# Eight products that compute s, spread between warm-up products, in a modulated-convolution and expert kernel

## The chip, the cores and the metric

The kernel runs on one Trainium2 chip, on all 8 of its cores; each core computes 8 of the 64 samples, and the cores exchange nothing. A core has the engines TensorE (PE), VectorE (DVE), ScalarE (ACT), GpSimd (POOL) and SyncE (SP, which issues the transfers here). The time is the device time of the slowest core, in microseconds (us).

## The reference

The input x is 64 samples of 64 channels by 1024. Two parts are computed one behind the other, and x is added at the end.

```
for i, typ in enumerate(('same', 'upsample', 'same', 'downsample')):
    s = style @ mod_w[i].T + mod_b[i]              # per sample and input channel
    weight = SCALE * w[i] * s[:, None, :, None]
    demod = rsqrt(sum(weight**2 over input channels and taps) + EPS)
    out = conv_or_blur(out, weight * demod) + b[i]
base = einsum('bth,oh->bto', out, W_up)            # 1024 x 1024
delta = the rank-8 product of the expert that the gate picks, per row
x + base + delta
```

So each sample has convolution weights of its own, which follow from its style vector: s first, then demod from s, then the scaled weights.

## The kernel before, in words

A core takes its 8 samples as four pairs (batches) i = 0 to 3, with a = 0 or 1 for the sample in a pair. For each pair four stages follow on TensorE: H (the first convolution, into the banks h0B and h1B), Q and R (the folded weights of the later three convolutions, bank qrB), Y (the product of R and H, bank yB), then the turn of Y (bank tB) and the large product with W_up (banks f0B, f1B, f2B, line 1347). The first pair is computed in plain fp32 on tables of its own, because the split tables of the other pairs aren't ready yet. No planner is at work: each engine's program is a list written by hand, and engines wait for each other on semaphores. Every engine works through its list in order, so a wait holds up all that stands behind it.

A product in fp32 is two MATMUL instructions in the trace; "instructions" below are those.

What stands around the change, on TensorE (lines 1368 to 1381), in order:

- `modulate_x` (line 1150): five warm-up products (`keep_busy`, line 1148, a 128x128 product of a tile of ones into f2B, which nobody reads), then the two narrow products that give s of the first layer for all 8 samples (line 1155, 8 columns each, into f1B).
- `modulate` (line 1158): eight narrow products, two for each of the four layers (line 1161, into f0B), a signal s_psum, then eight warm-up products, 16 instructions.
- `demod` (line 1166): waits for s_ready (the squares of s, from DVE) and w2_ready (the squared weights, from DVE and ACT), and makes the sums under the root (line 1171, 16 columns each).
- `first_h(a, f)` (line 1209): half f of H of sample a of the first pair, two products of 256 columns (line 1215). It waits for h_tab0_ready, the table of the first convolution scaled by s, which ACT writes (line 527) for each sample, and for that sample's x.
- `edge_h` (line 1175): the border columns (line 1179, 80 columns), which wait for POOL's xs_edge (line 375).
- `first_q` (line 1219): the first product of Q (line 1223), which waits for t0_ready, a table scaled with demod.

The list of DVE (lines 1016 to 1030) begins `sum_s()`, `scale_s0()`, `square_s()`, `square_w()`, `blur_v1()`, `sum_w()`, `blur_v3()`, `h_sum_table()`, `h_table_lo()`, `variances()`. The first of them, `sum_s` (line 899), waits for s_psum. `scale_s0` (line 895) waits for s0_psum and makes the s of the first layer, s0, from which ACT scales the table of H. `variances` (line 922) reads what `demod` made; from it come the root (ACT, line 548), its inverse, the scales E1 to E3, and the tables T0 that `first_q` reads (lines 558 and 961).

The list of ACT (lines 591 to 606) begins `seed_v1()`, `square_w()`, `seed_v3()`, `first_h_table(0)`, `copy_sums()` (line 532), `h_table_hi()`, `first_h_table(1)`, `fill_r_table(0)`, `root()`, `fill_t_table()`, `seed_v1n()`, `fill_r_table(1)`, `first_t()`, `h_from_psum(0, 0)`.

POOL's `tensor_tensor` on line 375 waits for the transfer of edge_in and for s0. SP's list of loads is not tied to TensorE's until line 339.

Of the kernel before, what the change touches and what calls it, by code (L numbers as in the profile page):

```python
# [20 lines left out]
def adaln_ffn_kernel(  # L21
# [35 lines left out]


    B, _, T = x.shape
    D = P  # L60
    ER = E * R
# [28 lines left out]
    with ctx:  # L90
# [1053 lines left out]
        def _(pe):  # L1144
            def keep_busy(n, bank=fB[2]):

                for _ in range(n):
                    pe.matmul(bank[:, 0:P], warm[:], warm[:], start=True, stop=True)  # L1148

            def modulate_x():  # L1150
                pe.wait_ge(warm_ready, 1)
                keep_busy(5)
                pe.wait_ge(l_mod, 16)
                for e in range(2):
                    mm = pe.matmul(s0P[C * e:C * e + C, :], modwT[:, 0:C], condT, start=True, stop=True, skip_group_check=True)
                mm.then_inc(s0_psum, 1)

            def modulate():
                for i in range(L):
                    for e in range(2):  # L1160
                        mm = pe.matmul(sP[C * e:C * e + C, B * i:B * i + B], modwT[:, C * i:C * i + C], condT, start=True, stop=True,
                                       skip_group_check=True)
                mm.then_inc(s_psum, 1)
                keep_busy(8)

            def demod():
                pe.wait_ge(s_ready, 1)
                pe.wait_ge(w2_ready, 1)

                for i in range(L // 2):  # L1170
                    mm = pe.matmul(dP.rearrange("p (h i b) -> p i h b", h=2, b=B)[:, i], w2_sum[:, i, :, :].rearrange("c a o -> c (a o)"),
                                   s_sq[:, i, :, :], start=True, stop=True)
                mm.then_inc(d_psum, 1)

            def edge_h():
                pe.wait_ge(xs_edge_ready, 1)
                ends = xs_edge[:].rearrange("c (s t) b -> c s t b", s=EDGES)
                for k in range(K):
                    mm = pe.matmul(heP, w_edge[:, 2 * k:2 * k + 2, :].rearrange("c a o -> c (a o)"), ends[:, :, k:k + 5, :], start=(k == 0), stop=(k == K - 1))
                mm.then_inc(he_psum, 1)  # L1180
# [28 lines left out]
            def first_h(a, f):  # L1209
                pe.wait_ge(h_tab0_ready, a + 1)  # L1210
                pe.wait_ge(x0_landed[a], 16)
                even, odd, next_even = X[:, 0, a, N:2 * N], X[:, 0, a, 2 * N + 2:3 * N + 2], X[:, 0, a, N + 1:2 * N + 1]
                xs = ((even, odd), (odd, next_even))[f]
                for t in range(2):
                    mm = pe.matmul(hB[a][:, N * f:N * f + N], h_tab0[:, a, t, :], xs[t], start=(t == 0), stop=(t == 1))  # L1215
                if f:
                    mm.then_inc(h_psum, 1)

            def first_q(a):
                pe.wait_ge(l_q_tab, 16)  # L1220
                pe.wait_ge(t0_ready[a], 1)
                for t in range(2):
                    mm = pe.matmul(qr_cols(0, a)[:, C * t:C * t + 3 * C], q_tab32[:, P * t:P * t + P], T0[:, a, :], start=(t == 0), stop=(t == 1),
                                   skip_group_check=True)
                mm.then_inc(q0_psum, 1)
# [141 lines left out]

            modulate_x()
            modulate()
            demod()  # L1370
            first_h(0, 0)
            first_h(0, 1)
            edge_h()
            first_h(1, 0)
            first_q(0)
            first_q(1)
            first_r(0)
# [156 lines left out]
```

## Time and profile before

| what | value |
|---|---|
| median of 3 runs | 113.87 us (113.72 to 115.2) |
| the profiled execution, own time | 113.6 us |
| its span, slowest core (core 5) | 111.8 us |
| spans of the 8 cores | 110.8 to 111.8 us |
| PE busy (core 5) | 107.8 us, 96% of the span |
| DVE busy | 81.6 us, 73% |
| ACT busy | 61.5 us, 55% |

The span runs from the first instruction to the last of a core; some 1.8 us of the execution's own time lie outside it. In a row of the timeline the first number is the start in us from the span's start, the second the time until the last of the merged instructions ends; "x16" counts instructions. The chain of waits is followed back from the last instruction: each piece begins where the one before it in the chain ended, so for products in a pipeline its rows are counted from end to end, and a group's time divided by its count is the step from one product to the next. PEclk is the TensorE clock granted by the profile's record, 1.00 being 2.4 GHz.

### The profile page before, as it was taken

The page shows a single profiled execution, that of the slowest core. Times are in us where ns is not written, and L with a number is a line of the kernel's source. Part 1 is how long each engine was busy: PE and PEld are TensorE (multiplying, and loading weights), DVE is VectorE, ACT ScalarE, POOL GpSimd, SP SyncE. Part 2 cuts the span into 40 slices and gives each one's busy share as a digit, 9 for nine tenths or more (in the row PEclk, how much of TensorE's full clock was granted, in tenths as well). Part 3 has the DMA queues.
Part 4 walks back from the last instruction along what each step waited for, and adds up shares of the span by engine and source line. Part 5 has one row for each costly group of instructions (what it writes and reads, how often), then busy time and mean ns, then how long its engine had stood idle before and what let it go on. Part 6 is the DMA issues. An engine that isn't in the chain of part 4 may idle for free.

```text
span 111.8 us, 1980 instructions; the slowest of 8 cores (110.8 to 111.8 us)
## 1 busy us (share of the span) xinstructions
PE 107.8 (96%) x719; PEld 103.6 (93%) x719; DVE 81.6 (73%) x190; ACT 61.5 (55%) x113; POOL 4.7 (4%) x26
## 2 busy tenths in 40 slices
PE   6999999999999999999999999999999999999990
PEld 6998878999999999999999999999999998999980
DVE  3296579899959999899799979799993943512301
ACT  5477589799399995865259535835924322200000
POOL 5001000000200000030000001000000000000000
PEclk9999999999999999999999999999999999999999
DMA  3899999718939000000008300000005600084021
GB/s 88 172 264 308 313 317 303 270 22 302 264 104 286 21 0 0 0 0 0 6 10 233 132 0 6 0 0 0 3 6 207 169 0 0 0 204 171 15 108 70
DMA packets 4185, 12.23 MB, mean 109 GB/s; under 512 B 432, under 2 KB 1072, under 8 KB 4176
## 3 DMA queue, kind: packets, MB, share of 16 engines
q1 hardware_dynamic: 4176, 12.10, 35.4%
q8 instruction: 6, 0.10, 0.3%
q14 instruction: 3, 0.02, 0.1%
HBM read 10.00 MB, written 2.10 MB: 108 GB/s over the span
## 4 chain that ended last, share of the span: by engine, by line
PE 96%; DVE 1%; issue 0%
PE f2B L1347 15%; PE f1B L1347 15%; PE f0B L1347 12%; PE yB L1320 8%; PE f2B L1148 6%; PE qrB L1306 5%; PE tB L1333 3%; PE yB L1244 3%; PE f1B L1244 3%; PE qrB L1294 3%; PE h0B L1215 2%; PE h1B L1320 2%; PE h0B L1320 2%; PE h1B L1215 2%; PE h0B L1281 1%; PE h1B L1281 1%
## 5 line engine op out<-in xcount | busy, mean ns | idle before, releaser
L1347 PE MATMUL f1B<-WT,YT 128*128 128x384 f32 x96 | 18.5, 339 | 0.0
L1347 PE MATMUL f2B<-WT,YT 128*128 128x384 f32 x96 | 18.4, 338 | 0.0
L1347 PEld LDWEIGHTS f2B<-WT,YT 128*128 128x128 f32 x96 | 16.5, 188 | 0.1
L1347 PEld LDWEIGHTS f1B<-WT,YT 128*128 128x128 f32 x96 | 16.5, 188 | 0.1
L1347 PE MATMUL f0B<-WT,YT 128*128 128x292 f32 x96 | 14.1, 298 | 0.0
L1347 PEld LDWEIGHTS f0B<-WT,YT 128*128 128x128 f32 x96 | 13.3, 188 | 0.2 <-issue 0.2
L1320 PE MATMUL yB<-G,RR 128*128 128x256 f32 x72 | 9.6, 282 | 0.0
L497 ACT ACTIVATE YT<-tB 128x512 fp32r<-128x512 f32 x8 | 4.7, 593 | 7.8 <-PE tB L1333 7.8
L1320 PEld LDWEIGHTS yB<-G,RR 128*128 128x128 f32 x72 | 9.0, 189 | 0.0
L795 DVE SCALAR_TENSOR_TENSOR Y<-yB,d_all,mid 128x510 f32<-128x510 f32 x6 | 4.5, 748 | 5.6 <-PE yB L1320 5.5
L801 DVE TENSOR_TENSOR YT<-tB,YT 128x512 fp32r<-128x512 f32 x8 | 5.5, 688 | 2.6 <-ACT YT L497 2.6
L1148 PE MATMUL f2B<-warm 128*128 128x128 f32 x26 | 6.3, 433 | 1.1 <-DVE warm L708 1.1
L806 DVE TENSOR_TENSOR WT<-stage,WT 128x584 fp32r<-128x584 f32 (+1 forms) x8 | 6.7, 858 | 0.1
L1148 PEld LDWEIGHTS f2B<-warm 128*128 128x128 f32 x26 | 5.7, 330 | 1.1 <-DVE warm L708 1.1
L456 ACT ACTIVATE G<-H 128x771 fp32r<-128x771 f32 x6 | 5.1, 846 | 2.4 <-DVE H L759 2.3
L1306 PE MATMUL qrB<-Q,stat 128*128 128x256 f32 x45 | 6.1, 286 | 0.0
L764 DVE TENSOR_TENSOR G<-H,G 128x771 fp32r<-128x771 f32 x6 | 5.7, 956 | 0.1
L502 ACT ACTIVATE zT<-tB 96x128 fp32r<-96x128 f32 x4 | 1.1, 274 | 8.6 <-PE tB L1354 8.6
L788 DVE TENSOR_TENSOR RR<-R,RR 128x768 fp32r<-128x768 f32 x6 | 5.7, 952 | 0.0
L1306 PEld LDWEIGHTS qrB<-Q,stat 128*128 128x128 f32 x45 | 5.5, 188 | 0.0
L473 ACT ACTIVATE RR<-R 128x768 fp32r<-128x768 f32 x6 | 5.0, 838 | 0.8 <-DVE R L783 0.8
L382 POOL COPY Y<-y_fix 128x2 f32<-128x2 f32 x6 | 2.7, 442 | 61.6 <-PE tB L1333 61.6
(189 smaller groups left out, 205.2 us busy)
## 6 DMA issues: line engine op xcount, KB each, us to landing
rows<-x SPq DMA_DIRECT2D x4, 512.0 KB, 5.2
X<-x_pairs SPq DMA_DIRECT2D x3, 514.0 KB, 6.4
rows<-ffn_w SPq DMA_DIRECT2D x2, 768.0 KB, 13.0
stage<-ffn_w SPq DMA_DIRECT2D x2, 768.0 KB, 10.3
out<-rows SPq DMA_DIRECT2D x3, 512.0 KB, 4.0
stage<-ffn_w SPq DMA_DIRECT2D x2, 584.0 KB, 8.3
X<-x_first SPq DMA_DIRECT2D x2, 257.0 KB, 5.4
stage<-lora_b SPq DMA_DIRECT2D x1, 384.0 KB, 5.6
```

What stands on the lines that cost most here:

```text
L456: nc.scalar.activation(G[:, a, HI, :, 0:N + 1], h_planes(a), ACT.Copy).then_inc(h_hi, 1)
L473: nc.scalar.activation(RR[:, a, HI, :], R32[:, a, :], ACT.Copy).then_inc(r_hi, 1)
L497: nc.scalar.activation(YT[:, i % 2, HI, :, C * a:C * a + C], tB[:, :].rearrange("p (c o) -> p c o", o=C), ACT.Copy).then_inc(yt_hi, 1)
L764: nc.vector.tensor_tensor(G[:, a, LO, :, 0:N + 1], h_planes(a), G[:, a, HI, :, 0:N + 1].bitcast(F32), ALU.subtract).then_inc(h_lo, 1)
L788: nc.vector.tensor_tensor(RR[:, a, LO, :], R32[:, a, :], RR[:, a, HI, :].bitcast(F32), ALU.subtract).then_inc(r_lo, 1)
L801: nc.vector.tensor_tensor(yt[:, LO, :, :], tB[:, :].rearrange("p (c o) -> p c o", o=C), yt[:, HI, :, :].bitcast(F32), ALU.subtract).then_i ...
L806: nc.vector.tensor_tensor(ffn_part(LO, r, c0, c0 + 2), ffn_raw(r, c0, c0 + 2), ffn_part(HI, r, c0, c0 + 2).bitcast(F32), ALU.subtract).the ...
L1148: pe.matmul(bank[:, 0:P], warm[:], warm[:], start=True, stop=True)
L1244: mm = pe.matmul(y0B[a][:, N * f:N * f + N], R32[:, a, P * (3 - t):P * (4 - t)], h, start=(t == 0), stop=(t == 3))
L1306: mm = pe.matmul(dst[:, :, C * r:C * r + 2 * C], stat[:, w, R_TAB + t, :], Q[:, :, m, :].rearrange("p a (j f c) -> p f a j c", f=2, c=C)[: ...
L1320: mm = pe.matmul(dst, RR[:, a, w, P * taps[t]:P * taps[t] + P], G[:, a, m, g, t:t + N], start=(n == 0 and t == 0), stop=(n == 2 and t == 1))
L1347: mm = pe.matmul(fB[r][:, 0:n], YT[:, j % 2, w, c, :], WT[:, m, c, n0:n0 + n], start=(k == 0), stop=(k == FP - 1))
```

## The change

The eight narrow products of `modulate` are no longer one block in front of eight warm-up products. Each layer's pair is followed by two warm-up products, except the last pair, which is followed by none; so there are six warm-up products instead of eight, and all of them stand ahead of the signal s_psum. Behind that, the first half of H of sample (0, 0) stands ahead of `demod`, its second half behind it, and `edge_h` moves behind the first half of H of sample 1. No other engine's list changes.

```diff
@@ modulate
                     for e in range(2):
                         mm = pe.matmul(sP[C * e:C * e + C, B * i:B * i + B], modwT[:, C * i:C * i + C], condT, start=True, stop=True,
                                        skip_group_check=True)
+                    if i < L - 1:
+                        keep_busy(2)
                 mm.then_inc(s_psum, 1)
-                keep_busy(8)
@@ the order of the list
             modulate_x()
             modulate()
+            first_h(0, 0)
             demod()
-            first_h(0, 0)
             first_h(0, 1)
+            first_h(1, 0)
             edge_h()
-            first_h(1, 0)
             first_q(0)
```

## Rows read from the trace of the kernel before

**Rows 1.** The page: the chain's shares of the span, by engine.
```profile
PE 96%; DVE 1%; issue 0%
```
**Rows 2.** Cores: span and mean granted clock.
```profile
core 2: 110.8 us, clock 0.997
...
core 5: 111.8 us, clock 1.000
```
**Rows 3.** Timeline of PE: first instructions of Q, on core 2, then core 5.
```profile
12.45 0.81 PE L1223 MATMUL qrB<-T,hq_tab 128*128 128x192 f32 x4
...
13.49 0.81 PE L1223 MATMUL qrB<-T,hq_tab 128*128 128x192 f32 x4
```
**Rows 4.** Chain of waits, core 5: start, time, engine, bank, line, count.
```profile
3.88 0.85 PE f0B L1161 x16
4.73 3.71 PE f2B L1148 x16
8.45 0.67 PE f0B L1171 x4
9.11 2.66 PE h0B L1215 x8
11.77 0.82 PE tB L1179 x6
12.59 1.06 PE h1B L1215 x4
13.65 0.65 PE qrB L1223 x4
```
**Rows 5.** The same, core 5, inside warm-up products, then inside H.
```profile
5.25 2.77 PE f2B L1148 x13
...
9.72 0.43 PE h0B L1215
```
**Rows 6.** Timeline of PE, core 5: warm-up, first H product; then core 3.
```profile
4.66 3.78 PE L1148 MATMUL f2B<-warm 128*128 128x128 f32 x16
...
8.95 0.77 PE L1215 MATMUL h0B<-X,h_tab 128*128 128x256 f32 x1
...
4.66 3.31 PE L1148 MATMUL f2B<-warm 128*128 128x128 f32 x16
7.82 0.52 PE L1171 MATMUL f0B<-s_sq,w_sum 128*128 128x16 f32 x4
```
**Rows 7.** Chain of waits, H of sample 0 on core 0, then core 2.
```profile
9.32 2.09 PE h0B L1215 x8
...
8.90 1.82 PE h0B L1215 x8
```
**Rows 8.** A stretch, core 5: us, PE, PEld, DVE, ACT, POOL busy, PEclk, DMA, GB/s.
```profile
4.70:8.20 3.50, 3.50 (x18) 3.50 (x17) 3.27 (x12) 2.63 (x8) 0.00 (x0) 1.00 0.90 250
```
**Rows 9.** Timeline of DVE, core 5.
```profile
4.78 0.19 DVE L899 TENSOR_TENSOR s_all<-f0B,mod 128x32 f32<-128x32 f32 x1 [2.63 <-PE f0B L1161]
5.00 0.23 DVE L895 TENSOR_SCALAR s<-f1B,mod 128x8 f32<-128x8 f32 x1
...
8.02 0.42 DVE L1002 TENSOR_TENSOR stat<-hq_tab,stat 128x256 fp32r<-128x256 f32 x1
9.15 0.19 DVE L922 TENSOR_SCALAR var<-f0B 128x32 f32<-128x32 f32 x1 [0.72 <-PE f0B L1171]
```
**Rows 10.** Timeline of ACT, core 5.
```profile
5.96 0.51 ACT L527 ACTIVATE h_tab<-hq_tab,s 128x256 f32<-128x256 f32 x1
7.27 0.31 ACT L532 ACTIVATE w_sum<-w_sum 128x128 f32<-128x128 f32 x1 [0.81 <-DVE w_sum L918]
...
7.79 0.49 ACT L527 ACTIVATE h_tab<-hq_tab,s 128x256 f32<-128x256 f32 x1
...
11.35 0.45 ACT L558 ACTIVATE T<-t_const,E 128x192 f32<-128x192 f32 x1
```
**Rows 11.** Timeline of POOL, core 5.
```profile
10.29 0.38 POOL L375 TENSOR_TENSOR xs_edge<-edge_in,s 64x96 f32<-64x96 f32 x1 [7.89 <-DMA edge_in<-conv_edge]
```

## The prediction

> **What bounds the kernel now.** I read the chain of waits first. It is TensorE nearly alone [rows 1], and its pieces at the start of the list follow each other without a gap [rows 4]. So time that TensorE gains or loses there should show in full at the end. The cores check this: the first product of Q starts at 12.45 us on core 2 and at 13.49 us on core 5 [rows 3], and the spans are 110.8 and 111.8 us [rows 2]. From that product on both take 98.3 us. The question is therefore a single one: when does `first_q` start on the slowest core, now 13.49 us?
>
> Next the steps inside the chain's pieces. A warm-up instruction takes 0.213 us (2.77 us by 13) and an H instruction 0.43 us on core 5 [rows 5]; later H instructions of the same shape take about 0.216 us (1.06 us for 4, of which some 0.2 us is the change from narrow to wide products) [rows 4]. That is a factor of two, the two levels 1.2 and 2.4 GHz. The granted-clock column says 1.00 already in the slow stretch [rows 8], so here only the steps show the level. Core 3 gets through its 16 warm-up instructions in 3.31 us instead of 3.78 us [rows 6]: 0.47 us less, at 0.10 us each the last 4 or 5 of them, so it rose at about 7.4 us. Core 5 needed 2.66 us for its 8 H instructions [rows 4], core 0 2.09 us and core 2 1.82 us [rows 7]. With 0.19 us for the change from narrow to wide, core 2 ran them all at 0.216 us (1.9) and core 5 three to four at 0.43 us, so core 5 rose at about 10.7 us. The clock rises between 7.4 and 10.7 us, differently on each core, never inside the narrow block, and always after at least 2.7 us of wide products behind it (7.4 less 4.66). The latest core is the slowest.
>
> Last the lists of DVE and ACT. The first waiting step on DVE is `sum_s`. It starts at 4.78 us, having waited 2.63 us for all of s, and only then comes s0 at 5.00 us [rows 9]. ACT makes the first H table from s0 at 5.96 us [rows 10].
>
> **The change, step by step (core 5).**
>
> *s comes later.* Before, the block ended at 4.73 us, where the warm-up piece begins [rows 4]. Now 3 x 4 warm-up instructions stand inside it: 12 x 0.213 = 2.56 us [rows 5]. Each return from narrow to wide costs more than a step: the first warm-up product ends at 5.25 us, 0.52 us after the last narrow one [rows 4, 5], so 0.3 us above 0.213. Three of these are 0.9 us. No row shows narrow products between wide ones three times over, so I bound this: 0 at the least (the overhead hidden), 0.9 us at the most, less a little for narrow products that end right behind a wide one. I take 0.8 us, since the one such place that the trace has costs 0.3. s then ends at about 4.73 + 2.56 + 0.8 = 8.1 us, 3.3 us later.
>
> *What is queued behind it.* On DVE all of it: s0 follows `sum_s`, so it ends at 5.23 + 3.3 = 8.53 us instead of 5.23 us [rows 9]. That s0's own two products still end early doesn't help. ACT starts the H table then, at 8.55 us, and ends it at 9.1 us (0.51 us [rows 10]). The two removed warm-up products, 4 x 0.213 = 0.85 us, are no gain: TensorE has nothing else until H and stands idle from 8.1 to 9.1 us.
>
> *H, first half.* Four instructions at the low clock: 0.77 us for the first [rows 6], 3 x 0.43 behind it, to 11.2 us. `demod` wants w2, whose last step ends at 7.58 us now (7.27 + 0.31 [rows 10]) and 3.3 us later 10.9 us; H covers that. The 0.67 us of `demod` [rows 4] end at 11.85 us, against 9.11 us before.
>
> *The chain of demod.* DVE gets to `variances` behind the table at 8.02 + 0.42 us [rows 9], which moves to 11.74 us; with `demod` at 11.85 us it starts at about 11.9 us, 2.7 us late. The T0 table, ended at 11.80 us before [rows 10], is then ready at 14.5 us. Before, TensorE had it 1.7 us early; now it may be the wait at `first_q`.
>
> *H, second half and sample 1.* At the low clock 0.19 + 4 x 0.43 = 1.9 us, to 13.75 us, then 4 x 0.43 to 15.45 us. The table of sample 1 moves from 8.28 us [rows 10] to 11.6 us and is not waited for. `edge_h` takes 0.82 us at the high clock [rows 4]; at the low one about 6 x 0.21 = 1.3 us, by the step of `demod`. It moves no wait into the path: POOL's input is there at 10.7 us [rows 11], held by its transfer and not by s0 at 8.53 us. What reads it on DVE comes nearer to `first_q` by one H half, which costs nothing as long as the first R products don't need it.
>
> *The clock.* Before, it rose 2.7 to 6.0 us behind the start of the long wide block at 4.66 us. Now no such block stands before H: pieces of 0.85 us, narrow products and fill between them, then a us of idleness. I let the same delays count from 9.1 us: the rise falls between 11.8 and 15.1 us, and the slowest of eight cores is at the late end, 15.1 us. Then H of sample 1 ends at 15.3 us, `edge_h` at 16.1 us, and the first four instructions of Q (0.2 us for the change to wide, 4 x 0.162 us) at 16.95 us. Before they ended at 14.30 us [rows 4]. The difference is +2.65 us.
>
> The Trainium skill ("TensorE: Matmul & The Clock Gate", Part 1, The HAM clock gate) says "the default state is throttled, and activity releases the throttle", which speaks against putting idle time where the clock has yet to rise. The trace agrees as far as it goes: no core rose before 7.4 us.
>
> *The sum.* The profiled execution has 113.6 us, so 116.25 us; the median shown is 113.87 us, 0.27 us above it. I predict the median: 116.5 us, rounded down to 116.4 us, as part of the return cost may hide.
>
> **The rivals.**
>
> *A: the clock rises early after all; not slower.* Wide pieces fill about two thirds of the new stretch, and no block of narrow products is left. If this makes every core rise by about 5 us, the last two groups cost half, s ends at 6.8 us (2.1 us late), H starts at 7.9 us, `demod` ends at 10.1 us, T0 is ready at 13.2 us, H and `edge_h` end at 12.7 us. Q's four end at 14.0 us, against 14.30 us: 113.6 us. It decides if the slowest of the eight cores rises before some 6 us. Against it: the first 2.4 us of wide products did not suffice on any core, and one core out of eight is enough to spoil it. Chance 0.09.
>
> *B: the clock costs little, DVE's chain is the bound.* If all cores rise by 11.8 us, H and `edge_h` end by 14.5 us, T0 at 14.5 us holds `first_q`, and Q's four end at 14.5 + 0.33 + 0.49 = 15.3 us: +1.0 us, 114.9 us. For it: cores 3 and 2 rose at once in their block. Against it: core 5 did not. Chance 0.15. The Trainium skill's same part holds the ramp penalty to under 1% of a typical span; as an estimate from that page this would be at most 1.1 us in all, and the time would come out at B's or below.
>
> *C: the returns to wide are free.* s ends 0.8 us earlier, and so does all that hangs on it: +1.85 us, 115.7 us. Against it: the 0.3 us at 5.25 us. Chance 0.14.
>
> *D: the clock stays low up to Q.* `edge_h` ends at 16.8 us and Q's first instructions partly run low: +3.4 us, 117.3 us. Part of the forecast's upper side, chance 0.07.
>
> **How the numbers follow.** Forecast with the sum above, 115.9 to 117.0 us: 0.55. The range 114.7 to 117.3 us takes in B, C and D and leaves out A and what I haven't thought of. The 2% at which a change can be told from none is 2.3 us, so the bound is 116.15 us. Slower by more: most of the forecast (0.45), D (0.07), little of C (0.02), together 0.54. Faster by over 2% would need 2.3 us, more than any case gives: 0.02. Same: 0.44.
>
> **What would show it.** DVE's s_all near 8.1 us instead of 4.78 us, with a wait of 5.9 us for f0B; the first H instruction at about 9.1 us with some 1 us of TensorE idle ahead of it, released by ACT's table on line 527; `variances` near 11.9 us; on the slowest core H instructions of 0.43 us until about 15 us; the first Q product near 16.1 us, and 98.3 us from there to the end. The prediction is wrong if s_all comes before 7 us, if `first_q` waits for T0 on the slowest core (B), or if the span behind the first Q product differs from 98.3 us, for then lateness is given back or added later on.

## The result, and the profile after

The changed kernel takes 119.75 us (119.49 to 130.06) against 113.8 us for the kernel before, a ratio of 1.0479 with a 95% interval of 1.0391 to 1.0568. It is slower, as forecast, but by 5.9 us instead of 2.5 us, and outside the range that ended at 117.3 us. One of its four runs, the 130.06 us, fell in a slower state of the chip, in which the four cores of one die have a granted clock of 0.81 to 0.87; the ratio leaves it out, and the median of the other three is 119.56 us. The profiled execution took 119.93 us.

The cores of the changed kernel, span and mean granted clock:

```profile
core 2: 117.8 us, clock 0.997
...
core 6: 118.2 us, clock 0.999
core 7: 115.3 us, clock 0.998
```

Before, the spans lay within 1 us of each other, 110.8 to 111.8 us [rows 2]. Now they run from 115.3 to 118.2 us: a loss of some 4 us that all cores share, and up to 3 us more on three of them (cores 2, 4 and 6; core 4 has 117.5 us).

The chain of waits of core 6, the slowest, in the changed kernel (start, time, engine, bank, line, count), which answers to [rows 4]:

```profile
4.08 0.21 PE f0B L1161 x4
4.29 1.15 PE f2B L1148 x4
5.45 0.32 PE f0B L1161 x4
...
8.39 0.34 PE f0B L1161 x4
...
8.76 0.20 DVE s_all L899
...
8.99 0.24 DVE s L895
...
9.25 0.52 ACT h_tab L527
...
9.81 2.07 PE h0B L1216 x4
...
11.89 1.01 PE f0B L1172 x4
12.90 1.89 PE h0B L1216 x4
14.79 1.71 PE h1B L1216 x4
16.50 1.50 PE tB L1180 x6
17.99 1.58 PE qrB L1224 x4
19.57 1.28 PE f0B L1224 x4
...
20.85 1.71 PE qrB L1232 x10
22.56 0.81 PE tB L1188 x6
```

What was TensorE alone now leads through DVE and ACT: all of s (`s_all`), then s0, then the H table, and only then the first H product at 9.81 us. From there every piece runs at the low step. The four instructions for sample 1 take 1.71 us (1.06 us in [rows 4]), `edge_h` 1.50 us (0.82), the two pieces of Q 1.58 and 1.28 us; the first Q piece before took 0.65 us. R takes 1.71 us where core 5 of before took 1.27 us; behind it the border product at 22.56 us has its high-clock time. So this core got the high clock at about 22 us. Core 7 of the same execution, same view:

```profile
14.40 1.69 PE h1B L1216 x4
16.09 0.82 PE tB L1180 x6
```

There it rose at about 16 us, the moment `edge_h` began. The eight cores fall into two groups: five rise at 16 to 17 us, cores 2, 4 and 6 at 21 to 22 us. Up to 16 us cores 6 and 7 do the same products, 0.2 to 0.4 us apart.

The waits on DVE and TensorE of core 6, in the timeline of the changed kernel, answer to [rows 9, 10]:

```profile
8.76 0.19 DVE L899 TENSOR_TENSOR s_all<-f0B,mod 128x32 f32<-128x32 f32 x1 [6.61 <-PE f0B L1161]
...
9.81 2.07 PE L1216 MATMUL h0B<-X,h_tab 128*128 128x256 f32 x4 [1.09 <-ACT h_tab L527]
...
15.13 0.45 ACT L558 ACTIVATE T<-t_const,E 128x192 f32<-128x192 f32 x1
...
17.93 1.65 PE L1224 MATMUL qrB<-T,hq_tab 128*128 128x192 f32 x4
```

DVE waits 6.61 us for s, TensorE 1.09 us for ACT's table. T0 ends at 15.58 us; `first_q` doesn't wait for it here, since TensorE itself gets there at 17.93 us only.

The account against core 5 of before: the first Q product starts 4.44 us later (17.93 against 13.49 us [rows 3]), and from there to the end it is 100.2 us instead of 98.3 us, because Q and the first R still run at the low clock. Together 6.3 us, the difference of the spans (118.2 less 111.8 is 6.4).

### The profile page after: what moved, and what is told of

Same layout as the page of the kernel before. It is cut to its first block, busy times and chain, and to the rows that moved or that the text cites. A ratio compares the mean times of both kernels' runs of the same rounds, so it can differ in the third digit from the quotient of the medians.

```text
span 118.2 us, 1972 instructions; the slowest of 8 cores (115.3 to 118.2 us)
## 1 busy us (share of the span) xinstructions
PE 113.0 (96%) x715; PEld 106.7 (90%) x715; DVE 81.6 (69%) x190; ACT 61.4 (52%) x113; POOL 4.8 (4%) x26
## 4 chain that ended last, share of the span: by engine, by line
PE 94%; DMA 2%; DVE 1%; ACT 0%; issue 0%
PE f2B L1348 14%; PE f1B L1348 14%; PE f0B L1348 11%; PE yB L1321 7%; PE qrB L1307 5%; PE h0B L1216 3%; PE tB L1334 3%; PE yB L1245 3%; PE f2B L1148 3%; PE f1B L1245 3%; PE qrB L1295 3%; DMA mod<-mods 2%; PE h1B L1216 2%; PE h1B L1321 2%; PE h0B L1321 2%; PE qrB L1232 1%
## 5 line engine op out<-in xcount | busy, mean ns | idle before, releaser
L1148 PEld LDWEIGHTS f2B<-warm 128*128 128x128 f32 x22 | 5.0, 325 | 1.1 <-DVE warm L708 1.1
```

## The experiments

Two causes were to be told apart. **L**, lateness: s comes 3.8 us later, and DVE's and ACT's lists with it. **K**, the clock: narrow products between the wide ones, and idle time, keep TensorE at the low step for longer. A third, **O**, was that the new order of the list costs.

**e2: the new order alone**, s in one block, eight warm-up products behind it.

```diff
             modulate()
+            first_h(0, 0)
             demod()
-            first_h(0, 0)
             first_h(0, 1)
+            first_h(1, 0)
             edge_h()
-            first_h(1, 0)
```

> The kernel before with the new order of TensorE's list alone (H of sample 0, first half, ahead of demod; edge_h behind H of sample 1), s still in one block with eight warm-up products behind it. Theory K (the low clock costs): the clock rises as before, 7.4 to 10.7 us, so the time is within 0.5 us of before, 113.5 to 114.3 us. Theory L (late demod and late T0 table cost): demod starts 0.9 to 1.9 us later, T0 is ready at 13 to 13.7 us, about when it is wanted; also at most +0.3 us. Theory O (the order itself costs, since what stood behind edge_h on DVE is late): at least 2 us of the 5.9 us, 116 us or more.

Measured: 114.05 us, ratio 1.0032 (1.0004 to 1.0059). O, which wanted 116 us or more, falls. The order costs 0.3%, and its chain on the slowest core (core 1) says why it isn't zero:

```profile
8.98 1.71 PE h0B L1215 x4
10.69 0.63 PE f0B L1171 x4
...
13.54 0.47 ACT T L558
...
14.14 0.89 PE qrB L1223 x4
```

H ahead of `demod` makes `demod` late, and the first Q product now waits for T0, on a core where TensorE alone would have been ready 0.2 us sooner.

**e4: no warm-up products behind s**, s early, the old order. TensorE has 16 instructions less.

```diff
                 mm.then_inc(s_psum, 1)
-                keep_busy(8)
```

> The kernel before without the eight warm-up products behind s; s stays in one early block (s_all on DVE at 4.8 us) and the list keeps the old order. TensorE does 3.7 us less work. Theory K: TensorE is idle from 4.7 us to about 7.7 us, the clock rises only after 14 us on the slowest core, and the time is 116.5 to 119 us. Theory L: s is early, so the time is that of before or less, 113.2 to 114 us.

Measured: 117.10 us, ratio 1.0307 (1.0281 to 1.0334). L says nothing is lost; K's range holds it. Core 2, its slowest, chain of waits:

```profile
8.73 3.60 PE h0B L1214 x8
12.33 1.50 PE tB L1178 x6
13.83 2.00 PE h1B L1214 x4
15.83 1.28 PE qrB L1222 x4
```

H starts at 8.6 us, before the 8.95 us of [rows 6], and still the first Q piece ends 2.8 us later than in [rows 4]. What differs is the steps: 3.60 us for eight H instructions against 2.66, 1.50 us for `edge_h` against 0.82, 2.00 us for H of sample 1 against 1.06. TensorE was idle for 3.00 us ahead of `demod`. Warm-up products that nobody reads are worth 3.3 us here.

**e8: the run of warm-up products broken by narrow pairs**, s and its signal early, the old order. This is the interleaving without any lateness of s.

```diff
                 mm.then_inc(s_psum, 1)
-                keep_busy(8)
+                for _ in range(3):
+                    keep_busy(2)
+                    for e in range(2):
+                        pe.matmul(fB[2][C * e:C * e + C, 0:B], modwT[:, 0:C], condT, start=True, stop=True, skip_group_check=True)
```

> The kernel before in its order and with s and its signal early, but the eight warm-up products behind it are replaced by three times (two warm-up products, one narrow pair whose result nobody reads). DVE and ACT are as early as before; demod starts at about 9.1 us instead of 8.2 us. If breaking the run of wide products by narrow pairs has no effect on the clock, +0.9 us: 114.7 us. Theory K (broken run keeps the clock low): rise at 12 us or later on the slowest core, 116 to 118 us.

Measured: 118.43 us, ratio 1.0428 (1.039 to 1.0466). Of the 4.8 us, 0.7 us is the longer block: where the narrow block begins at 3.88 us, `demod` begins at 9.15 us instead of 8.45 us (I had estimated 0.9). On core 4 another 0.6 us is the transfer of the modulation weights, which landed later; on core 5, where it didn't, the span is 116.0 us, 4.2 us above before. So 3.5 to 4.1 us come with the clock. The chain of its slowest core (core 4):

```profile
8.32 1.15 PE f2B L1148 x4
9.48 0.32 PE f2B L1167 x4
9.80 0.97 PE f0B L1174 x4
10.77 3.60 PE h0B L1218 x8
14.37 1.50 PE tB L1182 x6
15.86 2.00 PE h1B L1218 x4
17.86 1.28 PE qrB L1226 x4
19.14 0.82 PE f0B L1226 x4
```

TensorE has no gap here from 4.1 us on, DVE is early, and the low step stays until the second Q piece, the first that takes less than 1.28 us. Cores 2 and 5 do the same; the other five rise between 13 and 15 us and have spans of 113.8 to 114.2 us. That the engine was never idle was not enough on three of the eight.

**e7: the signal late, the run unbroken.** TensorE's products are those of e2.

```diff
-                mm.then_inc(s_psum, 1)
-                keep_busy(8)
+                keep_busy(7)
+                pe.matmul(fB[2][:, 0:P], warm[:], warm[:], start=True, stop=True).then_inc(s_psum, 1)
```

> The new order with s in one early block and eight warm-up products in one run behind it, as in e2, but the signal that s is there is given by the last warm-up product, at 8.5 us. TensorE's products are those of e2; only DVE starts as late as in the changed kernel. Theory L (lateness alone): T0 is ready at 15.2 us and first_q starts there at the earliest, 1.7 to 2.2 us behind before, so 115.6 us at least. Theory K adds that the idle time from 8.5 to 9.6 us again keeps the clock low on the slowest core: 117 to 118.7 us. If neither holds, 114 us as e2.

Measured: 119.39 us, ratio 1.0523 (1.0488 to 1.0558), as bad as the whole change, though nothing is interleaved; above the range that K and L together gave (118.7 us). Its cores, span and clock:

```profile
core 0: 113.0 us, clock 1.000
core 1: 115.9 us, clock 1.000
core 2: 117.3 us, clock 0.996
```

Core 0 rose inside the wide run, had 1.08 us of idle time ahead of H like the others, kept the high clock through it (four H instructions in 1.13 us), and had only the lateness to bear. Core 2 was still low when its 1.08 us of idle time began, and stayed low through Q.

**e11: e7 with the idle time filled** by three more warm-up products behind the signal.

```diff
                 pe.matmul(fB[2][:, 0:P], warm[:], warm[:], start=True, stop=True).then_inc(s_psum, 1)
+                keep_busy(3)
```

> e7 (new order, early block of s, eight warm-up products in one run, the signal given by the last of them) with three more warm-up products behind the signal, so that TensorE isn't idle while DVE and ACT make the first H table. DVE is as late as in the changed kernel, the run of wide products is broken nowhere. Theory K+L: the clock rises as before (7.4 to 10.7 us), only the lateness is left, T0 is ready at 15.2 us and first_q starts at 15.3 to 15.6 us: 115.5 to 116.2 us, 3 us less than e7 in spite of the added work. If lateness alone makes the loss of e7 (119.4 us), the time stays above 118.5 us.

Measured: 115.95 us, ratio 1.0188 (1.0154 to 1.0222). Three products more, and 3.4 us less than e7. The spans are 113.0 to 114.1 us, close together again. This is L by itself, 2.1 us; K and L together gave 115.5 to 116.2 us. The chain of its slowest core (core 0):

```profile
8.40 0.44 PE f2B L1164 x2
...
8.87 0.20 DVE s_all L899
...
14.84 0.46 ACT T L558
...
15.44 0.89 PE qrB L1224 x4
```

The chain runs through DVE and ACT for 6.4 us, from `s_all` to T0, and the first Q product waits for it at 15.44 us, 1.95 us behind before [rows 3]; 0.4 us of that is a late transfer, and core 3, without it, has the product at 14.86 us. The 0.89 us are one piece at the high step behind a wait; the same piece at the low step takes 1.58 us on core 6 of the changed kernel.

**e6: the changed kernel with its idle time filled** by the same three products.

```diff
                 mm.then_inc(s_psum, 1)
+                keep_busy(3)
```

> The changed kernel with three warm-up products (six instructions, 1.3 us at the low clock) added behind s_psum, where TensorE stood idle for 1.1 us. H starts 0.3 to 0.6 us later than in the changed kernel. Theory K: wide products now run on from 8.7 us without a break into H, the clock rises at 12 to 15 us instead of 16 to 22 us on the slowest core, time 115.5 to 117.5 us. Theory L: nothing on DVE comes earlier and H comes later, so 119.6 to 120.2 us.

Measured: 118.04 us, ratio 1.0395 (1.0359 to 1.0432). Neither range holds it. Five cores have spans of 113.7 to 114.2 us, three of 115.9 to 116.3 us. With the gap filled the high clock comes early enough on most cores, but on three the low step still lasts through H of sample 1 (on core 1 its four instructions take 1.71 us). In e8 the narrow pairs alone do this, in e7 the idle time alone, as e11 shows: each suffices for the slowest core.

**e3: the six warm-up products ahead of the narrow block**, otherwise the changed kernel.

```diff
             def modulate():
+                keep_busy(6)
                 for i in range(L):
...
-                    if i < L - 1:
-                        keep_busy(2)
                 mm.then_inc(s_psum, 1)
```

> The changed kernel with its six warm-up products of modulate put ahead of the narrow products of s instead of between them: same products, same lateness of s (s_all on DVE about 7.7 to 8 us, as the six take 2.6 us), same idle wait for ACT's table. Theory K: the wide products now make one run from 1.06 us with one short narrow break, the clock rises by 7 to 11 us on every core, and the time falls from 119.6 us to 114.5 to 116 us. Theory L: s is as late as in the changed kernel (0.5 to 0.8 us less), so the time stays above 118.5 us.

Measured: 118.73 us, ratio 1.0456 (1.0406 to 1.0507). K in the form in which I had it, that one run of wide products releases the clock, is wrong, and the time lies where L put it, above 118.5 us. The timeline of TensorE on core 2 shows what I had not thought of:

```profile
6.44 0.64 PE L1162 MATMUL f0B<-mod 128*64 128x8 f32 x16
8.17 1.13 PE L1215 MATMUL h0B<-X,h_tab 128*128 128x256 f32 x4 [1.09 <-ACT h_tab L527]
10.07 1.00 PE L1171 MATMUL f0B<-s_sq,w_sum 128*128 128x16 f32 x4 [0.77 <-ACT w_sum L532]
10.91 2.05 PE L1215 MATMUL h0B<-X,h_tab 128*128 128x256 f32 x4
```

The first four H instructions take 1.13 us, the high step, the next four 2.05 us, the low one. The clock had risen and fell again: `demod` at 10.07 us already has low steps (1.00 us; 0.59 us at the high clock on core 5), behind the narrow block, 1.09 us of idle time, four H instructions and another 0.77 us. Here the granted clock shows it too. The stretch from 12 to 16 us of this core, columns as in [rows 8]:

```profile
12.00:16.00 4.00, 4.00 (x13) 2.94 (x11) 1.28 (x9) 2.60 (x6) 0.00 (x0) 0.50 0.94 304
```

The cores part ways. Cores 2, 5 and 6 rose at about 6 us and core 7 behind them, and the other four only at 14 to 20 us. Core 5 had idle times of 1.10 and 0.77 us in the same places, never fell back, and has a span of 111.7 us, as before, although its s_all comes at 6.91 us. So lateness of 2.1 us costs nothing where the clock is high, and neither the idle time nor the narrow block decides by itself whether a core that has risen falls again. What decides it, these runs don't show.

**e9: `edge_h` behind both `first_q`**, otherwise the changed kernel.

```diff
             first_h(1, 0)
-            edge_h()
             first_q(0)
             first_q(1)
+            edge_h()
```

> The changed kernel with edge_h (border columns, 1.5 us of narrow, weight-bound products at the low clock) moved from ahead of first_q to behind both first_q. Same products. Theory K, in detail: on the slowest cores of the changed kernel the clock did not rise at about 19 us because the narrow edge_h stood at 16.4 to 18.0 us; with H and Q now in one wide run from 12.9 us on, every core rises by 16 to 17 us and the time falls to 116.8 to 118.3 us. If edge_h has no part in it, 119.5 to 120.2 us, since edge_u then waits longer for DVE.

Measured: 118.75 us, ratio 1.0458 (1.0438 to 1.0478). It lies 0.5 us above the range for K. The slowest core (core 7), chain of waits:

```profile
16.29 1.28 PE qrB L1224 x4
17.57 0.97 PE f0B L1224 x4
18.54 0.84 PE tB L1180 x6
```

The second Q piece is already partly at the high step, so even this core rose at about 18 us and not at 22 us. So the narrow `edge_h` held the clock down on the slowest cores, as far as one traced execution of each kernel tells. In time it gives 1.0 us against the changed kernel, by medians from different comparisons whose ratio intervals overlap; part of the gain goes to a new wait: `edge_h` ends at 19.4 us, and in the chain `edge_u` follows it only at 21.09 us, through four steps of DVE and the table of line 926.

**e10: s0 ahead of `sum_s` in DVE's list**, otherwise the changed kernel.

```diff
-            sum_s()
             scale_s0()
+            sum_s()
             square_s()
```

> The changed kernel with scale_s0 ahead of sum_s in DVE's list, so that s0 and ACT's first H table no longer wait for all of s. H of sample 0 starts right behind the narrow block at 8.6 us instead of 9.6 us. If H's late start is what costs, 1 us or more is gained: 118.6 us or less. If the bound is w2 (11.4 us, still behind sum_s) and the clock, the idle time only moves to between H and demod: 119.2 to 119.8 us.

Measured: 118.37 us (117.38 to 119.58), ratio 1.0414 (1.0325 to 1.0504). Inconclusive: the interval takes in both answers. The trace shows the second one's mechanism: on core 0 H starts at 8.72 us, right behind the narrow block, and `demod` then waits 0.85 us for w2, until 11.65 us. And it shows something else. On cores 1 and 3, which do the same products in the same order as in the changed kernel, the clock rose inside the interleaved stretch. Core 1, timeline of TensorE (the same four warm-up instructions take 1.22 us on core 0):

```profile
5.24 0.71 PE L1148 MATMUL f2B<-warm 128*128 128x128 f32 x4
...
13.50 0.89 PE L1224 MATMUL qrB<-T,hq_tab 128*128 128x192 f32 x4 [0.37 <-ACT T L558]
```

It rose at about 5 us, kept the high clock through 0.42 and 1.31 us of idle time, and its span is 111.9 us, as before the change.

**e1: the interleaving alone**, in the old order.

```diff
                                        skip_group_check=True)
+                    if i < L - 1:
+                        keep_busy(2)
                 mm.then_inc(s_psum, 1)
-                keep_busy(8)
```

> The kernel before with the interleaving alone (six warm-up products between the pairs of s), the list behind it in the old order, so that demod stands first. Theory K+L (late s holds H and demod back, the idle time keeps the clock low): demod waits for w2 until about 11.4 us, TensorE is idle from 8.7 us to there instead of to 9.6 us; 120 to 122 us, worse than the whole change at 119.6 us. If H ahead of demod brings nothing here, the two are equal within 0.4 us.

Measured: 120.67 us (118.47 to 120.96). Its runs lie too far apart to be compared with the changed kernel's, so whether the new order earns something once s is late stays open. Its lowest run, the traced one, lies 4.9 us above before, so the interleaving alone costs most of what the whole change does, or more. The wait is the one expected: on core 0 `demod` starts at 11.69 us, behind 3.18 us of idle time. On core 3 the clock rose at about 5 us, inside the interleaved stretch, and was low again in `demod` (1.00 us) behind 2.99 us of idle time.

**v2 and v3: towards a better kernel.** v2 drops the duplicate narrow products for s0, v3 does so too and puts `edge_h` behind both `first_q`.

```diff
                 pe.wait_ge(l_mod, 16)
-                for e in range(2):
-                    mm = pe.matmul(s0P[C * e:C * e + C, :], modwT[:, 0:C], condT, start=True, stop=True, skip_group_check=True)
-                mm.then_inc(s0_psum, 1)
@@ DVE
-                dve.wait_ge(s0_psum, 1)
-                nc.vector.tensor_scalar(s0[:], s0P, mod_b[:, 0:1], SCALE, ALU.add, ALU.mult).then_inc(s0_ready, 1)
+                nc.vector.tensor_scalar(s0[:], sP[:, 0:B], mod_b[:, 0:1], SCALE, ALU.add, ALU.mult).then_inc(s0_ready, 1)
```

> The kernel before without the two separate narrow products for the s of the first layer, which the block computes again; s0 is read from the block's result. Four instructions and 0.24 us less ahead of everything, s 0.2 us earlier. Faster by 0.2 us if the clock rises as before, 113.6 us; if the shorter narrow stretch also lets the slowest core rise earlier, up to 0.8 us: 113.0 us.

Measured: 113.52 us, ratio 1.0016 (0.9989 to 1.0043). No difference.

> The kernel before without the duplicate narrow products for s0 (as v2) and with edge_h behind both first_q. If the late edge_in transfer and the narrow stretch matter on the slowest cores, 113.0 to 113.4 us against 113.8 us; if the first Q product then waits for T0, nothing is gained: 113.5 to 113.9 us.

Measured: 115.43 us, ratio 1.017 (1.0149 to 1.0191). Slower by 1.7%; neither expectation holds. With `edge_h` later the first Q product starts sooner (11.4 to 12.6 us), but 99.9 us or more follow it instead of 98.3, and on core 1 it is 101.3 us: there the clock fell again, with a granted clock of 0.50 from 18 to 21 us, behind an idle time of 0.50 us. I didn't find a version that beats the kernel before.

## Why the prediction was wrong, point by point

**s late, through DVE's list: right, a little small.** Forecast 8.1 us, measured 8.56 us on six of the cores and 8.76 us on core 6, where the modulation weights landed 0.2 us later. Each return to wide costs the full 0.3 us (1.15 us for four instructions), which refutes rival C, and each narrow pair behind a wide product takes 0.32 us instead of 0.21. I had rounded the first down, and had counted the second as a small saving, though it costs 0.1 us a pair.

**H held by ACT's table with some 1 us of idle TensorE: right.** 9.61 us on most cores, 9.81 us on core 6, 1.09 us idle; forecast 9.1 us, the difference being that of s.

**The removed warm-up products are no gain: right.** TensorE is idle ahead of H, so nothing comes earlier without them. What they are worth for the clock the forecast left out; e4 prices all eight at 3.3 us.

**`demod` and T0: right in kind.** `demod` takes 1.01 us in the chain instead of 0.67. H was to cover the wait for w2 and just didn't: w2 is there at 11.75 us on core 6 and at 11.36 us on core 7, and `demod` ends 1.15 us behind it on both, as it does in e4, where it plainly waits (7.58 and 8.73 us). T0 is ready at 15.6 us instead of 14.5 us. Under a high clock this is the bound, as rival B had it, at 15.4 us (e11) instead of 14.5: 115.95 us instead of 114.9. Lateness alone is 2.1 us where B put 1.0.

**The clock: the step that failed.** "I let the same delays count from 9.1 us: the rise falls between 11.8 and 15.1 us". It fell between about 16 and 22 us. The delays of before were taken from a list in which 3.8 us of wide products and then H stood nearly without a break, and I carried them over to a list in which `demod` (1.0 us, narrow, low clock), `edge_h` (1.5 us) and the idle time stand between. That the clock would rise late and cost the time was right, and the term was mis-sized. The rule behind it came from one trace: "never inside the narrow block, and always after at least 2.7 us of wide products". It doesn't hold beyond that trace, and neither do the delays: in e10 two cores rose at about 5 us, less than 1 us behind a narrow pair, and in e8 three cores took more than 8 us from the start of H. By the forecast's own sum the difference is 17.93 less 16.1 us, 1.8 us at the first Q product, of which 0.7 us come from the later H start, 0.3 from `demod` and the rest from `edge_h` (1.50 us where the sum has 0.8) and H of sample 1 at the low step; and then 1.9 us behind it. That last part I had priced only in rival D (117.3 us), as if Q ran low "partly". The forecast also says that 98.3 us follow the first Q product; with a low clock there they are 100.2 us. Rival D was therefore the case that came, with 0.07, and it was priced 2.4 us too low, from the s and T0 terms and from Q and R.

**Rival A** (the clock rises early after all) did not come: in the traced execution no core rose before 15.9 us. But it isn't impossible on a single core. Cores 1 and 3 of e10 are what it describes, with a rise at about 5 us and a span of 111.9 us, and in other executions of the changed kernel one core has a span of 113.9 to 114.2 us. The forecast's own objection held: one core out of eight is enough to spoil it.

**"The latest core is the slowest"** was only nearly so before: core 3 rose first, at 7.4 us, and still has a span of 111.7 us, since its border columns waited for the transfer of edge_in, which landed at 10.96 us.

The Trainium skill ("TensorE: Matmul & The Clock Gate", Part 1) holds the ramp penalty to under 1% of a typical kernel span. The runs disagree for this kernel: e8 and e4 lose 3.5 us or more and 3.3 us of 114 through the clock, 3%. Its sentence that "the default state is throttled, and activity releases the throttle" agrees with e7 and e11, where three more warm-up products gave back 3.4 us; in e8, though, TensorE had work without a gap on three cores and still stood at the low step until Q.

Of the change's 5.9 us, e11 gives 2.1 us to the lateness of s and e2 0.3 us or less to the order (contained in the 2.1, since e11 has the new order too); the remaining 3.8 us are by subtraction the clock's, for which the broken run (e8) and the idle time (e7 against e11) are each enough. The two don't add up.

## What to carry to other kernels

In this kernel warm-up products did their work where they stood in one run directly ahead of the first real wide products. With narrow products between them (e8), or a microsecond of waiting behind them (e7), the slowest core got the high clock 8 us or more later, though core 0 of e7 had it in time. Test such a change on all eight cores and in several executions. Before moving a producer, read who is first in line on each engine that waits for it: here one wait at the head of DVE's list delayed two chains that didn't need the late half of the data. When the time is that of the slowest of eight cores and the clock rises at a different moment on each, price the unlucky core, and let its low clock run through everything that follows until the trace shows it high.

## What the hardware showed that I had not expected

- The high clock can be lost again without a long pause: in e3 four H instructions took 1.13 us on core 2 and the next four, 1.6 us later, 2.05 us, with no idle time above 1.09 us; core 5 of the same execution kept it through the same idle times.
- TensorE busy without a gap from 4.1 us did not get the high clock before about 19 us on three cores (e8), while the kernel before, whose sixteen warm-up instructions stand in one run, had it by 10.7 us on all.
- Cores that do the same products at the same times differ by 6 us in when the clock rises (changed kernel, 16 and 22 us), which spread the spans from 1 us to 3 us; in e10, with the same list on TensorE, two cores rose at about 5 us.
